# The third projection of dt one pair of states later in TensorE's order of the scan

### What does this kernel compute?

```python
dlt, b, c = (dbc[:, :, :R], dbc[:, :, R:R + N], dbc[:, :, R + N:])
dlt = jnp.einsum('bkrl,kdr->bkdl', dlt, dt_proj_w) + dt_proj_b[None, :, :, None]
dlt = jax.nn.softplus(dlt)
dA = dlt[..., None] * A_log[None, :, :, None, :]
phi = jnp.exp(-jnp.cumsum(dA, axis=3))
dbx = dlt[..., None] * jnp.swapaxes(b, 2, 3)[:, :, None] * xs[..., None]
h = phi * jnp.cumsum(dbx / (phi + 1e-12), axis=3)
y = jnp.einsum('bkdln,bknl->bkdl', h, c) + Ds[None, :, :, None]
```

### Which lines change?

In the step after a group's first two dt items, `bank_items` puts the third dt item at pair 1 instead of pair 0. The six z items of that step go to pairs 1, 2, 2, 3, 4, 5 instead of 0, 1, 1, 2, 3, 4. At each pair TensorE issues the triangle first and then the items, so one triangle more goes ahead of the third dt item. The order of the items among themselves stays, and so do the banks and the waits of each.

```diff
             g = due(s_ - 1, DT_LEAD)
             if g is not None:
-                items[0].append(("dt", g, 2))
+                items[1].append(("dt", g, 2))
             zs = [("z", s_ + 2, q) for q in range(0 if g is not None else 2, ZQ)] if real(s_ + 2) else []
             for i, z in enumerate(zs):
-                items[min(i if len(zs) == 4 else (0, 1, 1, 2, 3, 4)[i], 7)].append(z)
+                items[i if len(zs) == 4 else (1, 2, 2, 3, 4, 5)[i]].append(z)
```

### Where does the old version spend its time?

How to read it: one execution, slowest core, us unless ns; L and a number is a source line. 1 busy time by engine, 2 the same in 40 slices (tenths; PEclk the granted TensorE clock), 3 DMA queues, 4 the chain that set the end, 5 groups by cost and what they waited for, 6 DMA issues and landing times. The chain is left out here.

```text
span 2414.8 us, 31257 instructions
## 1 busy us (share of the span) xinstructions
PE 2084.5 (86%) x8844; PEld 1222.6 (51%) x8844; DVE 1984.8 (82%) x5148; ACT 1771.5 (73%) x2357; POOL 1462.6 (61%) x1340
## 2 busy tenths in 40 slices
PE   6578988889888889989888898888887896799996
PEld 3234544444444444445444444444444552499982
DVE  7379999998998999999999989999995497633337
ACT  2288898888988988888888889889992553433346
POOL 3566986876877868879878778788776000300001
PEclk9779999999999989999999999999999997799997
DMA  2331221221211212212212112112112100103011
GB/s 70 130 72 38 47 59 22 61 57 24 59 46 38 62 34 49 58 36 49 58 23 63 48 30 62 45 38 52 27 31 54 30 1 0 39 1 81 1 46 34
DMA packets 221584, 107.16 MB, mean 44 GB/s; under 512 B 187733, under 2 KB 217485, under 8 KB 219978
## 3 DMA queue, kind: packets, MB, share of 16 engines
q1 hardware_dynamic: 221138, 104.52, 17.6%
q0 software_dynamic: 112, 0.53, 0.1%
q10 hardware_dynamic: 168, 0.12, 0.0%
HBM read 74.90 MB, written 30.21 MB: 44 GB/s over the span
## 5 line engine op out<-in xcount | busy, mean ns | idle before, releaser
L517 PE MATMUL n_ps_s<-s_u,s_tri 128*128 128x384 f32 (+1 forms) x2240 | 989.1, 530 | 139.7 <-DVE s_u L821 138.1
L821 DVE SCALAR_TENSOR_TENSOR s_u<-s_phi,n_bc,n_ps_s 128x192 f32<-128x192 f32 x2336 | 849.4, 403 | 92.8 <-PE n_ps_s L517 92.8
L811 DVE SCALAR_TENSOR_TENSOR s_u<-s_u,n_bc,n_ps_x 127x192 f32<-127x192 f32 x2336 | 850.0, 403 | 6.3 <-ACT s_u L605 5.0
L713 POOL TENSOR_TENSOR n_half<-s_u 127x384 f32<-127x384 f32 x584 | 581.9, 1002 | 259.2 <-DVE s_u L821 245.1
L588 ACT ACTIVATE s_phi<-n_ps_z 128x512 f32<-128x512 f32 x876 | 502.1, 586 | 72.4 <-PE n_ps_z L480 71.2
L517 PEld LDWEIGHTS n_ps_s<-s_u,s_tri 128*128 128x128 f32 (+1 forms) x2240 | 357.1, 197 | 375.1 <-issue 203.9
L600 ACT ACTIVATE s_u<-s_phi,s_eps 127x1024 f32<-127x1024 f32 x438 | 503.2, 1149 | 24.5 <-DVE s_u L811 10.6
L605 ACT ACTIVATE s_u<-s_u 127x1024 f32<-127x1024 f32 x438 | 459.7, 1050 | 4.6
L480 PE MATMUL n_ps_z<-n_ad,n_z 96*128 96x256 bf16 (+3 forms) x1848 | 357.4, 289 | 44.9 <-ACT s_phi L588 28.3
L480 PEld LDWEIGHTS n_ps_z<-n_ad,n_z 96*128 96x128 bf16 (+3 forms) x1848 | 166.6, 102 | 394.5 <-issue 159.3
L717 POOL TENSOR_TENSOR n_half<-n_half 127x384 f32<-127x384 f32 x292 | 316.5, 1084 | 22.9
(11 more groups left out here) (209 smaller groups left out, 2383.7 us busy)
## 6 DMA issues: line engine op xcount, KB each, us to landing
n_z<-zc_scratch SPq DMA_DIRECT2D x876, 47.6 KB, 2.5
zc_scratch<-n_parts SPq DMA_DIRECT2D x54, 381.0 KB, 3.1
n_xg<-xi_scratch SPq DMA_DIRECT2D x14, 762.0 KB, 4.5
s_tw<-in_tw SPq DMA_DIRECT2D x8, 648.0 KB, 4.7
xi_scratch<-s_phi SPq DMA_DIRECT2D x3, 1152.0 KB, 4.2
xi_scratch<-s_u SPq DMA_DIRECT2D x3, 1152.0 KB, 8.2
p_ti<-in_ti SPq DMA_DIRECT2D x8, 432.0 KB, 3.8
s_low<-in_x SPq DMA_DIRECT2D x2, 864.0 KB, 8.8
```

What stands on the lines that cost most here:

```text
L517: nc.tensor.matmul(ps_s[0:ROWS + 1, i % 3, 0:2 * E], tri[0:n, :], xs[0:n, j % B, p * 2 * E:(p + 1) * 2 * E], start=True, stop=True).then_i ...
L713: p_.tensor_tensor(half[:, min(i, 1), :], x[:, 0:2 * E], x[:, 2 * E:4 * E], ALU.add).then_inc(halved, 1)
L811: ins = v_.scalar_tensor_tensor(by_gd(xs[0:ROWS, j % B, n * E:(n + 1) * E]), by_state(gs[0:ROWS, j % 2, :], n), scalar(j, ROWS, 0, n), by_ ...
L821: ins = v_.scalar_tensor_tensor(by_gd(xs[0:ROWS + 1, j % B, n * E:(n + 1) * E]), by_state(phi[0:ROWS + 1, j % PR, :], n), scalar(j, ROWS + ...
```

### How fast was the old version?

| the profiled execution | |
|---|---|
| its time | 2416.6 us |
| its span in the trace | 2414.8 us |
| TensorE, matmul busy | 2084.5 us (86%) |
| VectorE busy | 1984.8 us (82%) |
| ScalarE busy | 1771.5 us (73%) |
| GpSimd busy | 1462.6 us (61%) |
| mean granted clock of TensorE | 0.935 of full |

### Did it help?

Change in run time: -0.66%.

The changed kernel takes 2401.66 us (2398.21 to 2403.29), the kernel before 2417.36 us (2415.41 to 2418.16): 15.7 us less, a ratio of 0.9934, with a 95% interval of 0.9917 to 0.9952. It became faster, by less than half of what was forecast.

The account below looks back on a forecast made before the run. VectorE was taken to set the pace, idling mainly for triangles (92.8 us). About 2.1 us per group times 17, about 36 us off the kernel before, gave 2383 us, between 2373 and 2398, with 0.91 for faster.

Parts of the forecast that it names:

- VectorE's waits for two triangles end: In the group shown, the weighings at 1156.10 and 1158.86 lose their waits of 2.00 and 1.37 us for TensorE's triangles.
- The running sum then waits for GpSimd's product, so that not all 3.37 us come back: VectorE's running sum, now due at about 1156.7, must wait for GpSimd's product until about 1158.1.
- The third projection ends some 0.4 us sooner, and the product with it: TensorE no longer idles ahead of the projection; GpSimd's product ends at about 1158.1, not 1158.46; without this, 1.7 us per group.
- The sum begins about 2.1 us earlier in each group: VectorE's running sum begins at about 1158.1 in place of 1160.17, a gain of about 2.1 us per group.
- Hence 36 us in all: Over the running scan, about 2.1 us per group times 17 groups gives about 36 us.
- this delay lies under the wait and the sum: Exponent products behind the table load delay TensorE's next triangle only under the running sum's wait and its 1.27 us.

### Why was the prediction wrong?

The main cause of the measured outcome: the triangle (the cumulative sum on TensorE) that goes ahead of the third projection takes 55.1 us of waiting off VectorE (92.8 to 37.7 us), but 24.0 us of that come back as a wait for GpSimd's product of dt and x, and 16.7 us as longer running sums, which now run against GpSimd's halving (its adding up of the weighed states). What is left, 14.4 us, agrees with the 14.8 us by which the profiled scan shortened and with nearly all of the 15.7 us of the median.

- *VectorE's waits for two triangles end.* Right. In the group at 1150 us, 2.00 and 1.37 us of waiting went to nothing, and the weighings run 1.30 us apart.
- *The running sum then waits for GpSimd's product, so that not all 3.37 us come back.* Right: expected 1.4 us per group, measured 1.39 us in this group and 24.0 us in 16 waits.
- *The third projection ends some 0.4 us sooner, and the product with it.* Right in this group: the projection took 1.11 us in place of 1.52, and the product ended 0.40 us sooner, counted from the weighing three pairs ahead of the sum.
- *The sum begins about 2.1 us earlier in each group.* Right for this group, where it begins 2.08 us earlier against the same weighing. Over the whole scan the two waits together give 55.1 - 24.0 = 31.1 us, or 1.8 us for each of 17 groups, a little less than the 36 us that 17 times 2.1 us gave.
- *Hence 36 us in all.* Here the prediction failed. It ended its sum at the start of the running sums and took them, without giving a reason, to stay as long as they were (1.27 us for the first). They grew by 16.7 us, from a mean of 1292 to 1601 ns. In the group at 1150 us the stretch from the first sum to the copy that closes them went from 7.90 to 9.10 us: 1.20 of the 2.08 us were given back there. With GpSimd's halving cut to 4 columns in that step, the sums took 60.7 us in the changed kernel and 60.6 us in the kernel before: the halving lengthens them by 25.6 us with the change and by 9.0 us without it, and the difference is the growth. With the cut the change shortened the profiled scan by 29.2 us, one execution of each kernel, in place of 14.8. In the medians it was worth 19.3 us (2404.32 to 2384.99), against 15.7 us without the cut; of the 9.9 us between the two figures 5.0 us lie in stages behind the scan, most of the rest in the spread of the executions, and the reasons for both stay open.

Why the collisions became the rule: before, the first sum came 1.7 us after the product's end (1160.17 against 1158.46), when the halving beside it had 0.20 us left, and took 1.27 us; the third met none; only the second came early in a halving, 0.33 us into 1.00 us, and took 1.75 us. VectorE waits for the product now, and GpSimd's next halving is in the same engine's order behind the product. Both start at one moment: the sum at 1149.41 us, the halving at 1149.35 us, and the sum took 2.00 us. The backlog of halvings then meets the second and the third, 1.74 us each.

The Trainium skill states, in "GPSIMD Engine Reference", section "Key points", that GpSimd shares its SBUF interfaces with VectorE and that contention arises with VectorE instructions that have two SBUF inputs; "Trainium Architecture — The Big Picture", section "What this means for kernel authors", calls the sharing an exclusive lock. The traces agree: the running sum, which reads the same SBUF tile as both of its inputs, grew to 1.74 to 2.00 us beside a halving, while the weighing and the drive, with one of their two tensors in PSUM, kept a mean of 403 to 404 ns in the kernels before and after; in the kernel before, the weighings that began under a halving took 403 ns, and so did the others.

The wait for the product, which seems the next thing to remove, is worth little by itself. With the sums moved one pair later it vanished, and the wait for the triangle grew by 25.1 us (37.7 to 62.8); the kernel took 2399.9 us, against 2401.66. Behind the product's wait stands TensorE's next triangle, held by an exponent product that waits for ScalarE. That triangle is late because the change also moved the exponent products back a pair, and a table load of 1.28 us stands ahead of the exponentials that they wait for. The prediction had said that this delay lies under the wait and the sum; so it was, until the sum was moved.

### What carries over to other kernels?

When a bubble on the limiting engine is closed, go on past the point where it resumes: write down what each of its next operations will run beside, and price it by that neighbour, not by its mean so far. Here an operation of VectorE with two SBUF inputs was released by a GpSimd operation, started just when GpSimd's next one did, which was ready, and so met it in all 13 full groups. When a wait has come in place of another, removing it pays only if the one behind it, read from the other engines' timeline, is shorter.

### What did the runs show of the hardware?

In the collision the operation that comes second is lengthened. In the group after, the sum of 1152.62 us came 0.33 us into a halving, which kept its 1.00 us, and took 1.74 us instead of 1.27; the halving of 1153.37 us, which came 0.75 us into that sum, took 1.78 us instead of 1.00 and ended 0.79 us behind it. The lengths of the sums fit one reading, an estimate from these traces: what is left of GpSimd's operation, and then 1.07 us. With 0.67 us left a sum took 1.74 us, with 0.92 us left 2.00 us, with 0.85 us left of the quad addition (in the kernel with the cut and late sums) 1.93 us, and with 0.20 us left, in the kernel before, 1.27 us, which is its length alone.

TensorE's clock did not follow the length of an idle stretch alone. Windows of three kernels, by granted clock (start:end us, length, busy and matmuls, clock, DMA share, GB/s); first the changed kernel, then the same with the sums one pair later, then the kernel before:

```profile
1147.80:1151.00 3.20, 2.91 (x16) 1.00 0.00 0
```
```profile
1147.60:1151.00 3.40, 3.33 (x9) 0.52 0.00 0
```
```profile
1152.70:1160.20 7.50, 7.03 (x16) 0.54 0.00 0
```

In the first two, TensorE had stood idle for 1.49 us until ScalarE's exponential came. In one it went on at the upper level (2.4 GHz) and the triangle took 0.81 us; in the other the grant was near the lower level (1.2 GHz) and the triangle took 1.49 us. In the kernel before, the grant was 0.54 from 1152.70 to 1160.20 us, behind an idle stretch of only 0.76 us.

Nor is it a matter of the kernel: another group of the changed kernel shows the slow case.

```profile
307.64 0.61 PE L480 MATMUL n_ps_z<-n_ad,n_z 96*128 96x256 bf16 x2 [1.49 <-ACT s_phi L588]
...
308.04 1.49 PE L517 MATMUL n_ps_s<-s_u,s_tri 128*128 128x384 f32 x2
```

Each of the two kernels has 13 groups with this idle stretch, of 1.49 to 1.52 us. The triangle behind it took 0.81 us in seven and 1.47 to 1.49 us in six of them in the changed kernel, 0.81 us in four and 1.49 us in nine with the sums one pair later. What decides between the two was not tried. The change moved the clock as well: in the group shown the grant stayed at 1.00 from 1143.00 to 1151.00 us, where it had been 0.54 in the kernel before. How much of the 55.1 us of waiting belongs to the clock was not separated.
